# GpSimd scales and adds the fourth chunk of each group in the last stage of a transformer layer

## The diff under test

DVE now takes three chunks of a group. GpSimd takes the fourth as two instructions, a multiplication by `rstd` in place and an addition of `cx`, with a semaphore between them. It does so for group g - 1 after the power of group g, and for the last group at the end. The store of a group waits for both engines.

```diff
             for g in range(SEQS):
-                sp.wait_ge(c_done, 4 * g + 4)
+                sp.wait_ge(c_done, 3 * g + 3)
+                sp.wait_ge(c_done2, g + 1)
                 sp.dma_start(outf[g * 4 * C:(g + 1) * 4 * C, :].rearrange(four, p=P), cs[:, g * 4:g * 4 + 4, :]).then_inc(c_out, 16)
...
             for g in range(SEQS):
                 dve.wait_ge(c_rstd, g + 1)
-                for q in range(4 * g, 4 * g + 4):
+                for q in range(4 * g, 4 * g + 3):
                     nc.vector.scalar_tensor_tensor(cs[:, q, :], cs[:, q, :], cr[:, q, 1:2], cx[:, q, :], ALU.mult, ALU.add).then_inc(c_done, 1)
...
+            def add_last(g):
+                pool.wait_ge(c_rstd, g + 1)
+                alone(pool)
+                q = 4 * g + 3
+                nc.gpsimd.tensor_scalar(cs[:, q, :], cs[:, q, :], cr[:, q, 1:2], None, ALU.mult).then_inc(c_scaled, 1)
+                pool.wait_ge(c_scaled, g + 1)
+                nc.gpsimd.tensor_tensor(cs[:, q, :], cs[:, q, :], cx[:, q, :], ALU.add).then_inc(c_done2, 1)
+
+            pool.wait_ge(known_in, 16 * SEQS)
             for g in range(SEQS):
...
                 pool.wait_ge(c_var, g + 1)
                 nc.gpsimd.tensor_tensor(cr[:, at_g, 1], cr[:, at_g, 0], mhalf[:, 0:4], ALU.pow).then_inc(c_rstd, 1)
+                if g:
+                    add_last(g - 1)
+            add_last(SEQS - 1)
```

More of the change, by code:

```diff
@@ L229, in layer_kernel @@
         c_in = [sem(f"c_in{i}") for i in range(4)]
-        c_stats, c_mv, c_squared, c_var, c_rstd, c_done = (sem("c_stats"), sem("c_mv"), sem("c_squared"), sem("c_var"),
-            sem("c_rstd"), sem("c_done"))
+        c_stats, c_mv, c_squared, c_var, c_rstd, c_done, c_done2, c_scaled = (sem("c_stats"), sem("c_mv"), sem("c_squared"), sem("c_var"),
+            sem("c_rstd"), sem("c_done"), sem("c_done2"), sem("c_scaled"))
         passed = [sem("passed_dve"), sem("passed_pool")]
```

## The program it belongs to

```python
def _layernorm(x, axis=-1, eps=1e-05):
    m = jnp.mean(x, axis=axis, keepdims=True)
    v = jnp.var(x, axis=axis, keepdims=True)
    return (x - m) / jnp.sqrt(v + eps)

    x = L0_attn_x
    x = x + _layernorm(_L0_attn_ref(_layernorm(x, axis=-1), ...), axis=-1)
    x = x + _layernorm(_L0_ffn_ref(_layernorm(x, axis=-1), ...), axis=-1)
    return x
```

## Baseline

| what | value |
|---|---|
| median of 3 runs | 996.06 us (995.14 to 996.59) |
| the profiled execution | 998.37 us, span 996.4 us |
| DVE, ScalarE, GpSimd busy over the span | 691.2, 577.7, 570.4 us |
| last stage, DVE L1579 | 32 instructions, 13.3 us busy |
| last stage, ScalarE L1106 | 28 instructions of 404 ns and their 28 reads of the sum of 187 ns |
| last stage, GpSimd L1723 and L1725 | 7 of 378 ns and 8 of 1111 ns |

### Profiler output for the unedited kernel

The page is one execution under the profiler, slowest core; times in us unless marked ns, Lnnn a source line. Parts: engine busy times, 40 slices in busy tenths (PEclk is TensorE's granted clock), DMA queues, the critical chain, the costliest instruction groups (busy, mean ns, idle before and its releaser), DMA issues.

```text
span 996.4 us, 27786 instructions
## 1 busy us (share of the span) xinstructions
PE 891.0 (89%) x7892; PEld 634.9 (64%) x7893; DVE 691.2 (69%) x1907; ACT 577.7 (58%) x1282; POOL 570.4 (57%) x548
## 2 busy tenths in 40 slices
PE   3676999999999999999999977799999999999960
PEld 1344767777777867777777756466666666666640
DVE  4678889798889888888888976154545555555536
ACT  3755767767667767667677653254444444445434
POOL 2344656767767676676567563245555555555534
PEclk9777999999999999999999999899999999999995
DMA  9111222313223222222222210354343434334339
GB/s 315 47 38 60 75 70 81 97 49 97 79 64 90 85 56 86 69 74 79 58 86 90 64 45 23 106 139 81 53 64 53 60 56 58 59 53 64 58 35 336
DMA packets 84532, 80.97 MB, mean 81 GB/s; under 512 B 29168, under 2 KB 77440, under 8 KB 84320
## 3 DMA queue, kind: packets, MB, share of 16 engines
q1 hardware_dynamic: 68768, 61.56, 20.8%
q0 software_dynamic: 15712, 18.76, 11.6%
HBM read 54.06 MB, written 27.30 MB: 82 GB/s over the span
## 4 chain that ended last, share of the span: by engine, by line
PE 68%; DVE 16%; issue 6%; DMA 5%; ACT 3%; POOL 1%; DVEq 0%; SPq 0%; POOLq 0%; ACTq 0%
PE bank L541 53%; PE bank L844 3%; DMA shared_d<-res,sidx 3%; PE bank L664 3%; DVE sd L1281 2%; PE bank L656 2%; PE bank L639 2%; DVE aT L1187 1%; PE bank L603 1%; DVE w1s L1274 1%; DVE sg L1196 1%; ACT eg L1106 1%; PE bank L707 1%; PE bank L769 1%; DVE st L1463 1%
## 5 line engine op out<-in xcount | busy, mean ns | idle before, releaser
L541 PE MATMUL bank<-w1s,eT 128*128 x852 | 197.7, 382 | 6.9 <-DVE eT L1529 6.9
L541 PE MATMUL bank<-rT,wF 128*128 128x256 f16 x1536 | 186.3, 274 | 2.1 <-DVE sg L1196 1.8
L1707 POOL DMA_INDIRECT shared_d<-res,sidx x71 | 112.9, 1590 | 123.1 <-DMA shared_d<-res,sidx 68.2
L541 PEld LDWEIGHTS bank<-rT,wF 128*128 128x128 f16 x1536 | 144.8, 98 | 27.3 <-DVE sg L1196 5.8
L541 PEld LDWEIGHTS bank<-w1s,eT 128*128 128x128 f16 x852 | 83.8, 98 | 94.4 <-issue 10.3
L1548 DVE SCALAR_TENSOR_TENSOR eg<-bank,exp_scale,eg 128x512 f32<-128x512 f32 x71 | 53.3, 751 | 122.3 <-PE bank L541 115.4
L541 PE MATMUL bank<-w2s,eaT 128*128 x852 | 104.7, 273 | 0.7 <-issue 0.7
L541 PE MATMUL bank<-wA,xT 128*128 128x512 f16 x384 | 99.6, 399 | 4.9 <-DVE wA L1172 4.9
L1281 DVE SCALAR_TENSOR_TENSOR sd<-bank,sc,c 128x512 f32<-128x512 f32 x128 | 91.3, 745 | 17.9 <-PE bank L639 17.6
L541 PE MATMUL bank<-wF,aT 128*128 128x256 f16 x768 | 92.9, 280 | 7.4 <-DVE aT L1187 6.4
L1626 POOL TENSOR_TENSOR rcs<-qk,c 128x1024 f32<-128x1024 f32 x32 | 76.1, 2377 | 40.9 <-ACT qk L1006 40.8
(11 more groups left out here) (204 smaller groups left out, 1725.4 us busy)
## 6 DMA issues: line engine op xcount, KB each, us to landing
stage<-in_L_ffn_w SPq DMA_DIRECT2D x48, 512.0 KB, 3.5
xin<-in_L_attn_x SPq DMA_DIRECT2D x32, 128.0 KB, 2.8
res_d<-x SPq DMA_DIRECT2D x32, 128.0 KB, 2.1
rows_d<-rows SPq DMA_DIRECT2D x32, 128.0 KB, 1.8
shared_d<-ysh SPq DMA_DIRECT2D x32, 128.0 KB, 1.8
cx<-res_d SPq DMA_DIRECT2D x8, 512.0 KB, 4.2
cs<-shared_d SPq DMA_DIRECT2D x8, 512.0 KB, 6.4
out<-cs SPq DMA_DIRECT2D x8, 512.0 KB, 5.3
```

What stands on the lines that cost most here:

```text
L541: last = nc.tensor.matmul(bank, left, right, start=i == 0, stop=i == len(steps) - 1)
L1707: nc.gpsimd.indirect_dma_start(out=shared_d[:, :], in_=res[k][:, :], in_offset=None, out_offset=bass.IndirectOffsetOnAxis(ap=sidx[k][:, 0: ...
```

## Measured

The edit cost 1.2% of the run time.

The changed kernel took 1006.59 us (median of 15 runs, 998.0 to 1009.06) and the kernel before, timed beside it, 994.93 us (median of 15). The ratio is 1.0119, with a 95% interval of 1.0098 to 1.014: 11.7 us slower. The profiled execution took 1008.70 us, span 1006.4 us, against 998.37 and 996.4 us. The interval of the ratio, some 2 us to either side, leaves room for what lies between 10.0 and 11.7 us.

The account below looks back on a forecast made before the run. GpSimd was taken to bound the last stage: from 979.06 us, 9.9 us of six groups and 11.2 us of eight pairs end near 1000.2 us; with the 4.4 us store tail and about 1 us of delay, 1005.0 us (1002.0 to 1009.5).

Parts of the forecast that it names:

- Who sets the pace: In the last stage, GpSimd's period becomes 3.05 us a group, over ScalarE's 1.8 us, so GpSimd sets the pace.
- The pair: GpSimd's added 128x256 multiplication (0.5 us) and addition (0.62 us), with three gaps of about 0.08 us: 1.4 us a group.
- The small instructions: GpSimd's scaling and power in each group of the last stage: six more groups after the second power cost 6 x 1.65 = 9.9 us.
- DVE and GpSimd beside each other: DVE at work delays GpSimd's wide instructions in the last stage by 0.1 to 0.2 us a pair, about 1 us.
- The tail: After the last result, the store's 4.4 us stays, or shrinks by some tenths as the stores are spaced wider.
- The strongest way to the other side: GpSimd's wide instructions overlap its power and waits, ScalarE keeps the pace: about 995.7 us; no separate chance given.
- Room on GpSimd: In the last stage GpSimd follows ScalarE's period of about 1.8 us with under 0.2 us idle, so almost no room.

## Afterwards

### Why the prediction was right, and which of its terms were off

The kernel became slower (1006.59 us against 994.93 us) for one main reason: the two GpSimd instructions of the fourth chunk (a pair: 0.93 us of multiplication and 0.72 us of addition) stand in line with the power that every group needs, and GpSimd was already nearly full there. GpSimd's period rose from 1.79 to 3.21 us a group and its last addition ended 9.8 us behind the old end of DVE's work. With the multiplication alone taken out, the last stage, from its first load to the end, fell from 36.3 to 28.5 us (26.3 before the change); with no chunk on GpSimd and the new waits kept it took 26.1 us.

- **Who sets the pace.** It was forecast that GpSimd would take over from ScalarE and that DVE's shorter groups would not count. So it was: GpSimd has no idle time behind its second power, DVE waits 1.2 us ahead of each group, and all eight stores wait for GpSimd. What was saved, one DVE instruction of 0.48 us in each group, lay on no path.
- **The pair, taken as 1.4 us.** It took 1.82 us with its gaps (from the end of a power at 979.02 us to 980.84 us). The multiplication had been taken as 0.5 us, between the 128x4 instructions of its kind and the wide two-input one, and took 0.93 us: it is slower than the addition with two inputs. The addition took 0.72 us, not the 0.62 us of multiplications whose second input is a broadcast of few values. Eight pairs were 3.3 us dearer than forecast.
- **The small instructions, taken as 1.65 us a group.** They took 1.38 us: the scaling 0.26 us, as DVE's instruction beside it was nearly over, and the power 1.04 us, as DVE was idle. That gave 6 x 0.27 = 1.6 us back. The two errors partly cancelled: the last addition was put at 1000.2 us and ended at 1001.8 us.
- **DVE and GpSimd beside each other, taken as 1 us on GpSimd's wide instructions.** This step was wrong in place and too large. It was read from a mean of 0.83 us for a wide multiplication elsewhere, whose median was 0.62 us and longest 1.55 us. With DVE's scale-and-add instructions left out, the multiplication and the addition still took 0.93 and 0.72 us and the kernel 1006.19 us; the last stage was 0.6 us shorter, some 0.3 us of it in the small scalings and 0.2 us in the last multiplication. It was mostly DVE that lost, where it costs nothing: its three instructions took 1.98 us beside a pair, against 1.28 us beside the power in the kernel with all pairs at the end.
- **The tail, "4.4 us, or shorter by some tenths".** It was 4.6 us, and no longer the same thing: the last store took 1.0 us less, but GpSimd's drain, which ends 4.35 us after its last instruction and before was hidden behind the store, now ended the kernel. This term had been left out.
- **The strongest way to the other side** would have had GpSimd overlap its instructions. The timeline has them one behind another; eight pairs moved behind all powers took 1008.40 us, no less than in line.
- **Room on GpSimd.** It was forecast that GpSimd had almost none, and it had no more than its 0.2 us of idle time a group. It does not run faster when ScalarE is ahead either, since its scaling waits for the DVE instruction that its last power has released: with the first two groups' pairs alone, GpSimd stayed at 1.79 us a group although ScalarE was 2.9 us ahead, and the last result came 2.3 us later.

The forecast of 1005.0 us (1002.0 to 1009.5) against 1006.59 us held. The size rests on a sum in which two misjudged durations went opposite ways, and on 1 us of contention that was in the wrong place; that the last result came 9.8 us later where 8.2 + 1 us had been forecast is in part luck.

### What to carry to other kernels

Before work is moved to an engine with a smaller share of the whole span, read its row in the stage itself: GpSimd was busy 57% of this kernel (DVE 69%), but 1.5 of each 1.79 us in the last stage, and DVE and the stores waited for its result. Price the instruction on the engine that gets it, in the very form it will have; one DVE instruction of 0.48 us became two of 1.65 us together. And look for what the moved work frees: only the end of DVE's last group lay on the path here, so even a free hand-over had 0.4 us to win. Ask at last which engine will finish last: with two pairs given to GpSimd, the kernel whose last result was GpSimd's had a tail of 4.6 us behind it, and the one whose last result was DVE's 3.4 us.

### What the runs showed of the hardware that had not been expected

- **GpSimd's tensor_scalar with a pointer scalar is slow.** At 128x256 in fp32 it took 0.93 us, with DVE silent too, more than the 0.72 us of a tensor_tensor of two full inputs. The Trainium skill ("GPSIMD Engine Reference", section 4.1, "Engine selection") calls one-input work on GpSimd "roughly line-rate" and two-input work about twice as slow as VectorE. The second is near what the traces show: 0.72 us against 0.42 us for a DVE tensor_tensor of this shape earlier in the kernel. The first is not: a DVE tensor_scalar with pointer scalars took 0.41 us there, so this form was 2.3 times slower on GpSimd.
- **Of a GpSimd and a DVE instruction, the one that started second waited.** The 128x4 scaling took 0.20 us with DVE silent. With the first two groups' pairs alone it started 0.05 us behind DVE's first instruction, took 0.49 us and ended 0.06 us after it; in the changed kernel it started 0.2 us before the end of DVE's third instruction, took 0.26 us and again ended 0.06 us after it (984.30 and 984.24 us). A wide instruction waited too when it came second: the last multiplication, started at 999.91 us beside a DVE instruction that ran until 1000.21 us, took 1.09 us instead of 0.92. The other way round, DVE's third instruction of a group, started at 983.28 us beside GpSimd's addition (983.23 to 983.95 us), took 0.95 us instead of 0.48. The Trainium skill ("SBUF — State Buffer", section "SBUF: two separate sides") calls the shared ports "an exclusive lock", held by whoever starts first, for a DVE instruction with two SBUF inputs and a GpSimd one that reads SBUF. These rows agree, and so does the multiplication in its own length, which DVE did not change where the multiplication started first: 0.93 us with DVE at work and silent. In DVE's length it agrees only in part: while it ran for 0.93 us, DVE's first instruction, begun 0.04 us behind it, took 0.71 us and ended within it.
- **GpSimd's drain ends 4.35 us after its last instruction.** It did so in all eight traces, whatever GpSimd had done last. Where GpSimd finished last, in four kernels (changed, DVE's scale-and-add left out, pairs behind the powers, pairs of the last two groups), this drain ended the kernel, and SyncE's closing wait was 1.3 us. It did so too with the addition alone, where GpSimd's last instruction ended 0.7 us before DVE's; there the wait was 0.6 us. In the other three the last store hid the drain, and the wait was 0.2 us. What the 4.35 us are spent on no run varied.
